# The step at which ScalarE splits the softmax weights, the step at which their sums are inverted, and the place where the dispatch sums are drained

## The edit

In the combine phase ScalarE's split of a tile moves from 18 to 21 steps behind its exponential, VectorE's multiplication from 18 to 19, and TensorE's use from 22 to 23. The sums across partitions and their inversion move from step 1 to step 2 of the next chunk. In the dispatch phase the draining of the finished banks moves from just before the shift of the next step to directly behind the shift of the step in which the last gather of the banks is issued, ahead of that step's `total`.

```diff
@@ soft_dispatch_phase, VectorE
-            for k in range(NS + LAG + 1):
-                done = k - LAG - 1
+            for k in range(NS + LAG):
+                if k < NS:
+                    shift(k)
+                done = k - LAG
                 if done >= 0 and done % MP == MP - 1:
                     drain(done // MP)
-                if k < NS:
-                    shift(k)
                 if 1 <= k <= NS:
                     total(k - 1)
@@ soft_combine_phase
-    DIVIDE, LAG = 18, 22
+    DIVIDE, SPLIT, LAG = 19, 21, 23
@@ TensorE
-                if j == 1 and 1 <= c <= NC:
+                if j == 2 and 1 <= c <= NC:
                     sums(c - 1)
@@ ScalarE
-            for k in range(NK + DIVIDE):
+            for k in range(NK + SPLIT):
@@
-                if k >= DIVIDE:
-                    weights_high(k - DIVIDE)
+                if k >= SPLIT:
+                    weights_high(k - SPLIT)
```

## What the kernel has to compute

```python
# x: 16 rows of 512 tokens (8192 tokens x 256); 64 experts x 32 slots = 2048 slots
logits = (einsum('tzd,ed->tze', x, phi_w) + phi_b).reshape(t, z, n, p)
D = softmax(logits, axis=3)                       # over the 32 slots of an expert: dispatch
C = softmax(logits, axis=2)                       # over the 64 experts: combine
X_tilde = einsum('tznp,tzd->npd', D, x)
...                                               # per-slot norm, tanh, expert_w -> Y_tilde
Y = einsum('tznp,npH->tzH', C, Y_tilde)           # h + Y is the output
```

## The kernel as it stood

| | |
|---|---|
| time, median of 3 | 3180.02 us (3172.04 to 3180.82) |
| profiled execution: time / span | 3175.2 / 3173.5 us |
| mean granted TensorE clock | 0.896 |
| busy, whole span: PE / DVE / ACT / POOL | 84% / 71% / 38% / 48% |
| 1800 to 2000 us (dispatch), of 200: PE / DVE / POOL, clock | 192.63 / 188.56 / 135.34, 1.00 |
| 1300 to 1400 us (earlier expert stage), of 100: PE, clock | 100.00, 1.00 |
| 2840 to 2940 us (combine), of 100: PE / DVE / ACT / POOL, clock | 84.55 / 59.04 / 41.81 / 46.38, 0.95 |
| 2540 to 3140 us, ACT `comb_c_hi` waited for DVE `comb_cc` | 341.4 us in 204 waits |
| 2540 to 3140 us, DVE `comb_s` waited for ACT `comb_e` | 224.8 us in 182 waits |
| 2540 to 3140 us, PE `comb_y` for DVE `all_res`; PE `comb_s` for ACT `comb_tot` | 39.0 us; 29.5 us |
| mean of one: `comb_e`, `comb_s`, `comb_cc`, `comb_c_hi`, `comb_c_lo` | 593, 699, 678, 620, 1284 ns |
| mean of one reciprocal of `comb_s` (one per chunk) | 3353 ns |

### One profiled run, no edit

One profiled execution on the slowest core, in us unless ns is written; L12 is line 12 of the kernel. 1 busy time (PEld: TensorE's weight loads), 2 busy tenths in 40 slices (PEclk: granted clock), 3 DMA queues, 4 the chain that ended last, 5 costly groups with the idle time before them and its releaser, 6 DMA issues. The chain is left out here.

```text
span 3173.5 us, 47958 instructions
## 1 busy us (share of the span) xinstructions
PE 2678.7 (84%) x14830; PEld 2098.4 (66%) x14830; DVE 2255.8 (71%) x4853; ACT 1197.0 (38%) x2339; POOL 1527.0 (48%) x1757
## 2 busy tenths in 40 slices
PE   0888887888858999992899999999985888888888
PEld 0566665666648999992556555655552788877888
DVE  6677777777756565653899999998865655565555
ACT  0444444454523333331333333333321444444443
POOL 0465555565642222212666666666540344444445
PEclk9777878787868999996899999999995999999999
DMA  8000000000003222212222222233228432333331
GB/s 224 4 27 22 19 13 11 11 13 8 5 29 100 79 74 96 77 41 59 88 100 100 98 98 103 100 98 96 91 91 253 136 107 100 110 105 106 115 105 40
DMA packets 169014, 250.25 MB, mean 79 GB/s; under 512 B 33812, under 2 KB 83506, under 8 KB 168282
## 3 DMA queue, kind: packets, MB, share of 16 engines
q1 hardware_dynamic: 142904, 201.62, 19.3%
q0 software_dynamic: 15488, 35.49, 3.8%
q10 hardware_dynamic: 10402, 10.49, 1.0%
HBM read 140.77 MB, written 115.34 MB: 81 GB/s over the span
## 5 line engine op out<-in xcount | busy, mean ns | idle before, releaser
L1748 POOL TENSOR_TENSOR comb_c_lo<-comb_cc,comb_c_hi 128x512 fp32r<-128x512 f32 x256 | 328.3, 1284 | 394.5 <-ACT comb_c_hi L1725 384.3
L1278 PE MATMUL disp_a<-disp_w,disp_xn 128*128 128x512 f32 x1024 | 465.9, 596 | 20.9 <-DVE slots_acc L1441 16.2
L1701 PE MATMUL comb_y<-all_hi,comb_c_hi 128*128 128x256 f32 x1024 | 311.4, 304 | 39.0 <-DVE all_res L1797 39.0
L1315 ACT ACTIVATE disp_w<-disp_w 128x1024 f32<-128x1024 f32 x128 | 135.6, 1060 | 549.0 <-DVE disp_w L1418 549.0
L1278 PEld LDWEIGHTS disp_a<-disp_w,disp_xn 128*128 128x128 f32 x1024 | 193.3, 190 | 222.5 <-issue 175.8
L1776 DVE TENSOR_TENSOR comb_s<-comb_s,comb_e 128x512 f32<-128x512 f32 x224 | 156.6, 699 | 242.3 <-ACT comb_e L1737 241.3
L1725 ACT CAST comb_c_hi<-comb_cc 128x512 fp32r<-128x512 f32 x256 | 158.7, 620 | 397.6 <-DVE comb_cc L1791 369.5
L1701 PE MATMUL comb_y<-all_lo,comb_c_hi 128*128 128x256 f32 x1024 | 299.0, 292 | 0.0
L1701 PE MATMUL comb_y<-all_hi,comb_c_lo 128*128 128x256 f32 x1024 | 298.4, 291 | 0.0
L1346 POOL TENSOR_TENSOR disp_halves<-disp_w 128x512 f32<-128x512 f32 x128 | 165.5, 1293 | 215.6 <-ACT disp_w L1315 215.0
L1351 POOL TENSOR_TENSOR disp_w<-disp_w,disp_ru 128x1024 f32<-128x1024 f32 x128 | 250.0, 1953 | 5.4 <-DVE disp_ru L1429 5.4
(11 more groups left out here) (270 smaller groups left out, 7598.3 us busy)
## 6 DMA issues: line engine op xcount, KB each, us to landing
scratch_logits<-disp_lb SPq DMA_DIRECT2D x128, 512.0 KB, 2.7
comb_lt<-scratch_logits SPq DMA_DIRECT2D x64, 1024.0 KB, 5.1
moe_raw<-L_attn_W SPq DMA_DIRECT2D x16, 1024.0 KB, 6.9
sexp_ew<-L_ffn_expert_w SPq DMA_DIRECT2D x64, 256.0 KB, 3.6
scratch_dispatched<-att_zero ACTq DMA_DIRECT2D x10, 1024.0 KB
moe_xrow<-scratch_dispatched SPq DMA_DIRECT2D x40, 256.0 KB, 4.6
scratch_expert_rows<-moe_y POOLq DMA_DIRECT2D x40, 256.0 KB, 3.1
out<-all_res SPq DMA_DIRECT2D x16, 512.0 KB, 6.9
```

Source lines behind the costliest of these rows:

```text
L1278: mm = pe.matmul(p_a[bank % 3][:], xn[:, g % 2, 2 * m + a, h * (P + 1):h * (P + 1) + P], w[:, k % RING, a * QS:(a + 1) * QS], start=m == 0 ...
L1315: act.activation(w[:, k % RING], w[:, k % RING], ACT.Exp).then_inc(S["e"], 1)
L1701: mm = pe.matmul(p_y[bank % 3][:, a * D:(a + 1) * D], lhs[:, k % WEIGHTS, cs], rhs[:, j, :], start=j == 0 and a == 0 and n == 0, stop=j == ...
L1748: pool.tensor_tensor(c_lo[:, k % WEIGHTS, :], cc[:, k % WEIGHTS, :], c_hi[:, k % WEIGHTS, :].bitcast(F32), ALU.subtract).then_inc(S["clo"], 1)
```

## Timing with the edit

The kernel now needs 4.9% less time.

The changed kernel takes 3025.78 us (median of 4, 3023.53 to 3029.6), the kernel before 3180.42 us beside it: 154.6 us less, a ratio of 0.9514 (95% interval 0.9484 to 0.9544).

A forecast was written before the change was run, and what follows sets the result against it. The prediction took TensorE, at 2.10 us a step, to bound combine once the split no longer waits for the product. Saving 126 us in combine and 8 in dispatch gave 3180 - 126 - 8 = 3046 us, between 3022 and 3078.

The forecast's parts named there:

- A ring of two engines sets the pace of combine: Combine: ScalarE's exponential, VectorE's addition and product, and ScalarE's split run one after another, 2.47 us a step.
- TensorE becomes the bound, a chunk takes 35.7 us: Combine: with the split later, TensorE's 2.10 us a step sets the pace; a chunk falls from 44.46 to 35.7 us.
- the 0.9 us allowed for maxima and gaps: Combine: some 0.9 us a chunk for maxima and small gaps, counted within the 35.7 us.
- 233 steps in which both halves of the work run give 128 us: Combine: 233 x (44.46 - 35.7) / 16 = 128 us saved.
- less 2 for one more step of filling: Combine: one more step of filling takes about 2 us off the 128 us saved.
- Dispatch saves 8 us: Dispatch: drains behind the shift free banks before TensorE's gathers want them; 8 us counted of 16.2 us waits, VectorE 94% busy.
- The sums one step later: Combine: moving the sums one step later takes the wait for `comb_tot` away; no separate saving given.
- The way to slower, a lower clock under full load: Combine: TensorE might get 1.2 GHz for half the steps, about 3266 us; 0.02 for slower by over 0.3%.

## Review

### Why the prediction was right

The main cause of the 154.6 us (3180.42 to 3025.78 us, ratio 0.9514) is that ScalarE's split was taken out of a ring in the combine phase. Before, ScalarE's exponential, VectorE's addition, VectorE's product and ScalarE's split ran strictly one after another in each step, 2.47 us from start to start, because both engines execute their lists in order and the split waited for a product that stood behind the addition of the newest exponential. With only the split moved two steps behind the product, the kernel took 3036.15 us against 3180.31: 144 of the 155 us. With every step number as before and only VectorE's product put ahead of its addition, it took 3038.45 us. Two different edits at the same ring give nearly the same time, and in both TensorE was busy for 300 of 300 us in the middle of combine, against 261.65 before. The dispatch part gave the rest: with the drains alone moved the kernel took 3165.48 us, 14.8 less.

Point by point:

- **A ring of two engines sets the pace of combine, 2.47 us a step.** Right. In the trace of before, the starts of addition, product, split, exponential and the next addition lie 0.61, 0.71, 0.53 and 0.62 us apart, which is 2.47; 11 of a chunk's 16 steps have this length, and the other five, in which VectorE also adds up, inverts and takes maxima, make the chunk 44.46 us. Without the ring the step is 2.11 us.
- **TensorE becomes the bound, a chunk takes 35.7 us.** The bound was right, the size slightly off: 35.07 us were measured, and TensorE is busy for 300 of 300 us between 2600 and 2900 us of the new trace. Of the difference, 0.1 is a slip in the sum (16 x 2.10 is 33.6, not 33.7); the rest is the 0.9 us allowed for maxima and gaps, of which less than 0.4 was needed, as there are no gaps.
- **233 steps in which both halves of the work run give 128 us, less 2 for one more step of filling.** The form was right. With 35.07 in the place of 35.7 the same product gives 137 us, and the trace shows 136.8. The filling was mis-sized: though one step longer, it took 1.7 us less, and the work behind the last logits 2.6 us less. In all combine lost 141.1 us where 126 were counted.
- **Dispatch saves 8 us.** Right in kind, too small: 14.8 us with the drains alone. The wrong step was to halve the 16.2 us of TensorE's waits for the drains because VectorE is 94% busy there. VectorE's idle time was itself waiting for TensorE's logits, and that wait shrank by 14.4 us, from 58.0 to 43.6.
- **The sums one step later take TensorE's wait for the chunk's total (`comb_tot`) away.** True of that wait, but it was worth nothing measurable by itself. With only the sums, product, split and use moved one step later the kernel took 3176.18 us, ratio 0.999 (0.9977 to 1.0003). In 450 us of combine TensorE then waited 35.0 us for exponentials, where it had been 6.2. And with the split alone moved, the sums at their old step caused no wait in the middle of combine. This step was not a term of the sum, so it cost no accuracy.
- **The way to slower, a lower clock under full load.** It did not come. The granted clock in the middle of combine rose from 0.93 to 1.00. The low stretches of before lay behind idling: 0.52, mostly the 1.2 GHz level, in the 2.7 us after TensorE had waited 2.80 us. The Trainium skill (TensorE: Matmul & The Clock Gate, Part 1) says that the throttled state is the default and activity releases it; these rows agree.

The forecast of 3046 us was 20 us too high. The terms give 15 in combine (9 for 35.07 instead of 35.7 us a chunk, 6 for filling and tail) and 7 in dispatch; the 2 us by which they exceed 20 lie within the spread of the runs. All the misses point the same way, so none of them hid another. How much the lower clock would cost on its own was not tried.

### What to carry to other kernels

When two in-order engines hand work back and forth in every step, write down the ring: if the distances from start to start around it add up to the observed step and neither engine waits for anything outside it, its length is the bound, however low the busy shares are (here 59% of VectorE and 41% of ScalarE). Cut it where an operation of this step waits for the newest result without needing it, by moving it some steps back or by swapping two neighbours in one engine's list; either brought the kernel from 3180 to below 3040 us here. A wait of TensorE behind such a ring can be a mere remainder of it: with the wait for the chunk's total taken away alone, TensorE waited for exponentials in its place, 50.0 us in all against 54.7, and the time stayed as it was.

### What the runs showed of the hardware

A VectorE reciprocal of 128x512 fp32 numbers in PSUM (the memory into which TensorE writes) took 3.35 us, where a multiplication of the same size took 0.68: five times as long. Hidden behind a full TensorE it cost nothing; in the ring it held up both engines. The faster combine also draws its logits faster, 133 to 141 GB/s in its middle against 106 to 111 before, and that brought no new wait for a load: `comb_l` waited once for `comb_lt`, 2.4 us, as against 1.3 before.
